# Attention weights kept as two stored parts, token groups unrolled on TensorE

**Profiler page.** How to read it: one execution, slowest core, us unless ns; L and a number is a source line. 1 busy time by engine, 2 the same in 40 slices (tenths; PEclk the granted TensorE clock), 3 DMA queues, 4 the chain that set the end, 5 groups by cost and what they waited for, 6 DMA issues and landing times.

```text
span 1133.4 us, 20852 instructions
## 1 busy us (share of the span) xinstructions
PE 991.0 (87%) x6536; PEld 911.9 (80%) x6540; DVE 748.4 (66%) x1184; ACT 528.3 (47%) x1006; POOL 697.2 (62%) x542
## 2 busy tenths in 40 slices
PE   6899998979999979989979967789799999999970
PEld 5899997868988768988868966688799999999970
DVE  5744457988757988757998765953165555665536
ACT  4444544434434434534434435513475445664422
POOL 6878776877655867655887657622824543435515
PEclk9999999999999989999999988988989999999995
DMA  5253452212231212231222243000233323233105
GB/s 177 95 171 120 145 188 74 67 51 71 89 109 48 89 64 72 88 109 48 73 81 71 88 143 118 14 1 1 65 107 125 101 86 123 67 125 118 66 20 220
DMA packets 55128, 104.51 MB, mean 92 GB/s; under 512 B 8559, under 2 KB 28563, under 8 KB 52755
## 3 DMA queue, kind: packets, MB, share of 16 engines
q1 hardware_dynamic: 48658, 85.62, 23.5%
q0 software_dynamic: 6400, 17.99, 4.2%
HBM read 81.93 MB, written 23.76 MB: 93 GB/s over the span
## 4 chain that ended last, share of the span: by engine, by line
PE 58%; DVE 14%; issue 13%; POOL 6%; ACT 4%; DMA 3%; DVEq 0%; POOLq 0%; ACTq 0%; SPq 0%
PE proj_ps L636 15%; PE y_ps L823 14%; PE val_ps L648 6%; PE y_ps L679 6%; PE proj_ps L808 5%; PE mixed_ps L670 4%; POOL w_slot L441 2%; PE score_ps L660 2%; POOL sq_sum L521 2%; PE score_ps L808 1%; ACT hid_p L1026 1%; PE mixed_ps L808 1%; PE turn_ps L693 1%; ACT square L923 1%; DMA rows_in<-slot_rows 1%
## 5 line engine op out<-in xcount | busy, mean ns | idle before, releaser
L636 PE MATMUL proj_ps<-x_all,w_slot 128*128 (+1 forms) x1164 | 302.0, 404 | 10.8 <-DVE x_all L1336 9.2
L636 PEld LDWEIGHTS proj_ps<-x_all,w_slot 128*128 128x128 f32 x1164 | 213.5, 192 | 51.1 <-DVE x_all L1336 9.2
L441 POOL TENSOR_TENSOR w_slot<-w_stage,w_slot 128x512 fp32r<-128x512 f32 (+1 forms) x166 | 205.1, 1259 | 3.2 <-ACT w_slot L980 3.2
L823 PE MATMUL y_ps<-w_p,hid_p 128*128 128x256 f32 x1344 | 175.3, 290 | 11.4 <-issue 8.6
L823 PEld LDWEIGHTS y_ps<-w_p,hid_p 128*128 128x128 f32 x1344 | 171.0, 198 | 12.5 <-issue 10.0
L521 POOL TENSOR_TENSOR sq_sum<-sq_sum,square 128x512 f32<-128x512 f32 x64 | 83.6, 1306 | 150.3 <-ACT square L923 148.9
L554 POOL TENSOR_TENSOR w_p<-stage,w_p 128x2048 fp32r<-128x2048 f32 x16 | 74.0, 4627 | 116.9 <-ACT w_p L1040 110.2
L679 PE MATMUL y_ps<-wo,gated 128*128 128x256 f32 (+1 forms) x768 | 110.7, 295 | 18.1 <-POOL gated L524 18.1
L648 PE MATMUL val_ps<-w_slot,x_st 128*128 128x256 f32 x768 | 107.0, 290 | 18.0 <-DVE v_sb L1127 8.5
L679 PEld LDWEIGHTS y_ps<-wo,gated 128*128 128x128 f32 x768 | 101.8, 197 | 25.5 <-POOL gated L524 19.5
L917 ACT ACTIVATE tanh_qk<-proj_ps 128x512 f32<-128x512 f32 x130 | 77.2, 597 | 91.6 <-PE proj_ps L636 91.6
(11 more groups left out here) (208 smaller groups left out, 1708.7 us busy)
## 6 DMA issues: line engine op xcount, KB each, us to landing
w_stage<-in_wp SPq DMA_DIRECT2D x100, 256.0 KB, 3.0
stage<-in_w SPq DMA_DIRECT2D x16, 1024.0 KB, 5.0
w_stage<-in_wp SPq DMA_DIRECT2D x66, 128.0 KB, 2.5
wo_stage<-in_wout SPq DMA_DIRECT2D x33, 256.0 KB, 2.6
slot_rows<-init_row POOLq DMA_DIRECT2D x8, 650.0 KB, 5.8
rows_in<-slot_rows SPq DMA_DIRECT2D x8, 650.0 KB, 4.1
expert_out<-init_row POOLq DMA_DIRECT2D x8, 512.0 KB, 6.1
part<-expert_out SPq DMA_DIRECT2D x8, 512.0 KB, 6.9
```

The costliest lines, as they stand in the source:

```text
L441: g_.tensor_tensor(out=w_slot[1][:, a:b], in0=w_stage[:, a:b], in1=w_slot[0][:, a:b].bitcast(F32), op=ALU.subtract).then_inc(s["w_split"], 1)
L636: m = nc.tensor.matmul(proj_ps[bank][:], w_slot[i][:, a:a + HD], x_all[k][:, c:c + 1, bass.ds(g * GT, GT)].rearrange("p a t -> p (a t)"), ...
L823: nc.tensor.matmul(to, hid[i][:, f, t], w2_p[k][:, f * C:(f + 1) * C], start=(f == i == k == 0), stop=False)
```

**Starting point.**

| what | us |
|---|---|
| median of 3 runs (lowest, highest) | 1133.7 (1127.74, 1134.04) |
| the profiled execution | 1135.06 |
| its span in the trace | 1133.4 |
| TensorE busy in the span | 991.0 (87%) |
| VectorE busy | 748.4 (66%) |
| GpSimd busy | 697.2 (62%) |
| ScalarE busy | 528.3 (47%) |

**Reference program.**

```python
qkv = silu(einsum('bnf,of->bno', x, w_qkv))        # 16 heads x (q, k, v) of 128
...
o_inter = einsum('bhmd,bhde->bhme', qi * q_decay, kv)
qk = einsum('bhmd,bhnd->bhmn', qi, ki) * diag_decay
o_intra = einsum('bhmn,bhne->bhme', qk, vi)
...
out = norm_w * (out * rsqrt(mean(out * out, -1) + EPS))
gate = sigmoid(einsum('bnf,of->bno', x, w_gate))
attn = einsum('bno,fo->bnf', gate * out, w_out)
...
x = layernorm(x + attn)
x = layernorm(x + wkv(w, u, x, ctx))
x = layernorm(x + moe(x))
```

**Patch.** The weights are loaded raw and split in the first group of tokens only. Both parts of each piece, and of the scaled output weights, are then stored to scratch tensors in HBM (`w_parts`, `wo_parts`), and the three later groups load the two parts straight into the buffers that TensorE reads, each piece as soon as its last reader in the pair before is done. TensorE's program for these groups is written out instead of looped over; with fixed addresses the projections of values read the tokens where they lie, and the copy `x_st` of each group's tokens is gone. The projections of q and k that ran ahead into a pair after the last one, whose results nothing reads, are left out, with the weight loads and splits behind them. The fills of the scratch for the experts' slots move from group 0 to group 1, those of the experts' output into the shared expert's stage (after its first eight rests on GpSimd), and eight empty scatters of the first batch are gone. In group 0 ScalarE now waits, before it overwrites a piece, for the store of the piece before.

```diff
+        w_parts = nc.dram_tensor("w_parts", [NP, P, 2, WCOLS], F32).ap()
+        wo_parts = nc.dram_tensor("wo_parts", [NP, P, 2, 2, C], F32).ap()
...
-            x_st = [sb(f"x_st{i}", [P, CC, GT], F32R) for i in range(2)]
-            w_slot = [sb(f"w_slot{i}", [P, WCOLS], F32R) for i in range(2)]
+            w_both = sb("w_both", [P, 2, WCOLS], F32R)
+            w_slot = [w_both[:, i, :] for i in range(2)]
...
+            def store(name, hp):
+
+                a, b = PIECES[name]
+                sp.dma_start(w_parts[hp, :, :, a:b], w_both[:, :, a:b].bitcast(F32)).then_inc(s["st_" + name], 16)
+
...
+            def parts_in(name, hp):
+                a, b = PIECES[name]
+                sp.dma_start(w_both[:, :, a:b].bitcast(F32), w_parts[hp, :, :, a:b]).then_inc(s["in_" + name], 16)
+
...
+            def stores(hp, raw, raw_qk0):
+
+                wait_apart(sp, s["wo_split"], hp + 1, s["sp_waits"])
+                store_wo(hp)
+                if raw:
                     load_wo(hp + 1)
-
-                    for n, (name, ahead) in enumerate((("g0", 1), ("v", 1), ("qk1", 1), ("g1", 1), ("qk0", 2))):
-                        wait_apart(sp, s["w_split"], NPIECE * (g * NP + hp) + n + 2, s["sp_waits"])
-                        piece(name, hp + ahead)
-
-                with sp.Fori(0, NP - 1) as hp:
-                    pieces(hp)
-                if not first:
-                    store_x2T(g - 1)
-                pieces(NP - 1)
-
-            group(0, True)
-            with sp.Fori(1, NG) as g:
+                for n, name in enumerate(("g0", "v", "qk1", "g1")):
+                    wait_apart(sp, s["w_split"], NPIECE * hp + n + 2, s["sp_waits"])
+                    store(name, hp)
+                    if raw:
+                        piece(name, hp + 1)
+                if raw:
+                    wait_apart(sp, s["w_split"], NPIECE * hp + 6, s["sp_waits"])
+                    store("qk0", hp + 1)
+                if raw_qk0:
+                    piece("qk0", hp + 2)
+
+            def in_g0_v_wo(it, hp):
+
+                wait_apart(sp, s["proj0_done"], ONE + 3 * it + 2, s["sp_waits"])
+                parts_in("g0", (hp + 1) % NP)
+                wait_apart(sp, s["val_done"], ONE + 2 * it + 2, s["sp_waits"])
+                parts_in("v", (hp + 1) % NP)
+
+                wo_in((hp + 1) % NP)
+
+            def in_qk1_g1(it, hp):
+
+                wait_apart(sp, s["proj0_done"], ONE + 3 * it + 3, s["sp_waits"])
+                parts_in("qk1", (hp + 1) % NP)
+                wait_apart(sp, s["proj1_done"], ONE + 3 * it + 3, s["sp_waits"])
+                parts_in("g1", (hp + 1) % NP)
+
+            def in_qk0(it, hp):
+
+                wait_apart(sp, s["proj1_done"], ONE + 3 * it + 4, s["sp_waits"])
+                parts_in("qk0", (hp + 2) % NP)
+
+            def group(g, last):
+                mixing_inputs(g - 1)
+                for hp in range(NP):
+                    it = g * NP + hp
+                    if hp == NP - 1:
+                        store_x2T(g - 1)
+                    if not (last and hp == NP - 1):
+                        in_g0_v_wo(it, hp)
+                        in_qk1_g1(it, hp)
+                    if not (last and hp >= NP - 2):
+                        in_qk0(it, hp)
+
+            with sp.Fori(0, NP - 2) as hp:
+                stores(hp, True, True)
+            stores(NP - 2, True, False)
+            sp.wait_ge(s["st_qk0"], 16 * NP)
+            in_qk0(NP - 2, NP - 2)
+            stores(NP - 1, False, False)
+            for name in ("wo", "g0", "v", "qk1", "g1"):
+                sp.wait_ge(s["st_" + name], 16 * NP)
+            in_g0_v_wo(NP - 1, NP - 1)
+            in_qk1_g1(NP - 1, NP - 1)
+            in_qk0(NP - 1, NP - 1)
+            with sp.Fori(1, NG - 1) as g:
                 group(g, False)
+            group(NG - 1, True)
...
                     for i, name in enumerate((("g0", "v"), ("qk1", "g1", "qk0"))[r]):
-                        split_rest(piece_n + 2 * r + i, name)
-                    if r == 0:
+                        if name in split:
+                            split_rest(piece_n + 2 * r + i, name)
+                    if r == 0 and split_out:
                         split_wo(g * NP + hp + 1)
                     mixing(2 * r + 1)
...
             zero_sums(0)
-            pair(0, 0, lambda place: cut_decays(3, slice(2, NH)) if place == 2 else None)
-            fill(0)
-            with pool.Fori(1, NP) as hp:
-                pair(0, hp, lambda place: None)
-                fill(hp)
-
-            pool.wait_ge(s["scattered"], FILLED)
-            pool.wait_ge(s["combined"], FILLED)
-            with pool.Fori(1, NG) as g:
+            pair(0, 0, lambda place: cut_decays(3, slice(2, NH)) if place == 2 else None, PIECES, True)
+            with pool.Fori(1, NP - 2) as hp:
+                pair(0, hp, lambda place: None, PIECES, True)
+            pair(0, NP - 2, lambda place: None, ("g0", "v", "qk1", "g1"), True)
+            pair(0, NP - 1, lambda place: None)
+
+            def group(g, first_batch):
                 for hp in range(NP):
                     def step(place):
-                        mixing(g - 1, PLACES * hp + place)
+                        mixing(g - 1, PLACES * hp + place, first_batch)
                         if hp == place == 0:
 
                             wait_apart(pool, s["ms_done"], ONE + g, waits)
                             zero_sums(g)
+                        if first_batch and place in (1, 3) and hp < NP // 2:
+                            fill_slots(2 * hp + place // 2)
                     pair(g, hp, step)
+
+            group(1, True)
+            with pool.Fori(2, NG) as g:
+                group(g, False)
...
             mix_steps("ms", "stats1")
             shared_rests(0)
+            for n in range(NP):
+                fill_out(n)
...
-                                         x_all[k][:, c:c + 1, bass.ds(g * GT, GT)].rearrange("p a t -> p (a t)"),
+                                         x_all[k][:, c, g * GT:(g + 1) * GT],
...
-            def values(it, h):
+            def values(it, g, h):
 
                 pe.wait_ge(s["val_free"], ONE + 2 * it + h)
                 for b in range(GB // 2):
                     for n, (c, i, k) in enumerate(products):
                         a = PIECES["v"][0] + c * 2 * HD
-                        t = (h * GB // 2 + b) * T
-                        m = nc.tensor.matmul(val_ps[:, b, :], x_st[k][:, c, t:t + T], w_slot[i][:, a:a + 2 * HD],
+                        t = g * GT + (h * GB // 2 + b) * T
+                        m = nc.tensor.matmul(val_ps[:, b, :], x_all[k][:, c, t:t + T], w_slot[i][:, a:a + 2 * HD],
                                              start=(n == 0), stop=(n == len(products) - 1))
                 m.then_inc(s["val_done"], 1)
...
+            def weights(name, it, loaded):
+
+                if loaded:
+                    pe.wait_ge(s["in_" + name], 16 * (it - NP + 1))
+                else:
+                    pe.wait_ge(s["w_split"], NPIECE * it + list(PIECES).index(name) + 1)
+
+            def first_qk(it, g, j, loaded):
+                if j == 0:
+                    weights("qk0", it, loaded)
                 project(j, 3 * it, "qk0", g, j)
 
-            def pair(g, hp, last, mixing, first=False, start=False):
+            def pair(g, hp, last, mixing, first=False, start=False, loaded=True):
 
                 it = g * NP + hp
 
-                g_next = (g + 1) % NG if last else g
-                pe.wait_ge(s["w_split"], NPIECE * it + 3)
-                values(it, 0)
+                g_next = g + 1 if last else g
+                weights("v", it, loaded)
+                values(it, g, 0)
                 scores(it, 0)
 
+                weights("g0", it, loaded)
                 project(0, 3 * it + 1, "g0", g)
                 if not start:
                     outs(it - 1, 1, first)
...
-                first_qk(it + 1, g_next, 0)
-                first_qk(it + 1, g_next, 1)
+                if g_next < NG:
+                    first_qk(it + 1, g_next, 0, loaded or last)
+                    first_qk(it + 1, g_next, 1, loaded or last)
...
+            for g in range(1, NG):
                 for hp in range(NP):
                     pair(g, hp, hp == NP - 1, lambda place: mixing(g - 1, PLACES * hp + place), first=(hp == 0))
...
-            def split_lead(name, n):
+            def split_lead(name, n, stored=True):
 
                 a, b = PIECES[name]
                 act.wait_ge(s["w_" + name], 16 * n)
+                if stored:
+                    act.wait_ge(s["st_" + name], 16 * (n - 1))
                 nc.scalar.copy(w_slot[0][:, a:b], w_stage[:, a:b]).then_inc(s["w_lead"], 1)
 
...
-            def stationary(g):
-
-                for i in range(2):
-                    v.tensor_copy(x_st[i][:], x_all[i][:, :, bass.ds(g * GT, GT)].bitcast(F32)).then_inc(s["x_st_done"], 1)
-
```

(112 more changed lines are left out.)

56 lines of the change are left out of this document (28 added, 28 removed).

**Effect.** Run time went down by 4.4%.

The changed kernel takes 1082.47 us (median of 4 runs, 1078.46 to 1085.43) against 1132.7 us for the kernel before (4 runs): a ratio of 0.9562, 95% interval 0.9518 to 0.9605, 50 us less. The profiled execution of the changed kernel, 1078.46 us with a span of 1076.7 us, is the fastest of its four, and that of the kernel before, 1135.06 us, was slower than its four timed ones, so the two spans differ by 56.7 us.

A forecast was written before the change was run, and what follows sets the result against it. The prediction took TensorE to bound attention wherever its operands are ready. Its terms, 20 + 10 + 5 + 5 - 3 = 37 us less, gave 1097 us, in a range from 1072 to 1119.

The forecast's parts named there:

- TensorE as the limit wherever its operands are ready: In attention TensorE bounds the kernel when operands are ready: busy throughout from 60 to 160 us, 658 matmuls in 100 us.
- About 65 us as the most to be had in the three groups: Later three groups: waits and slower matmuls take about 21 us in each 160, some 65 us, the most recoverable there.
- 20 us from waits for GpSimd: Three later groups: TensorE's 22 us of waits behind GpSimd, for gated values and split weights, go nearly whole, 20 us.
- Half of the 20 us of waits for VectorE: Three later groups: 10 of TensorE's 20 us behind VectorE go, as mixing keeps VectorE busy for 124.74 of 160 us.
- 5 us of slower issue: Three later groups: 5 us expected back from slower issue.
- 5 us from the twelve needless matmuls at the end: On the path to the last gate, leaving these out gives at most 12 x 0.404 us, say 5.
- 3 us lost to the moved fills and the wait for the stores: Eight GpSimd fills in the shared expert's stage cost about 2 us; group 1's wait for the last stores 1 us.
- loads of both parts that land late: Strongest slower case: these hold TensorE 2 us in each of 24 pairs, stores delay group 0; ends near 1148 us.
- The rivals for the cause: Theories in the experiments against GpSimd's load: TensorE's own program (loop, run-time addresses, copied tokens), or ScalarE's copies, held the groups up.

**Why the prediction was right, and where a size in it was off.**

Main cause. The change took 50 us off (1132.7 to 1082.5), and 41 of them come back when GpSimd's six subtractions per pair alone are put back into the three later groups, on data that nothing uses (1123.8 us). They did not cost this much by holding weights back: before the change TensorE waited for split weights for only 5.6 us in those groups. With the subtractions put back, two ways show in the trace.

- VectorE is delayed. While GpSimd works through such a chain, operations of VectorE that read two SBUF tiles, or scale or clip one, take longer, though not all of them. One of 128x1024, a minimum, took 5.7 us with the subtractions and 0.7 without, while one that reads PSUM took 684 and 683 ns. VectorE works in order, so the operation of attention behind it came late. TensorE's waits for VectorE's values and masked scores rose from 7.6 to 21.1 us.
- GpSimd itself is late, the more so where VectorE stood in its way. TensorE's waits for its rest of the gated values rose from 4.8 to 20.5 us, the longest 3.9.

Behind such a wait TensorE's clock was granted at half for a time (0.50): in the kernel before, TensorE ran dry for 3.3 us behind VectorE, and then twelve matmuls took 2.93 us in place of 1.60.

The runs bear on the two ways so far. GpSimd held in the changed kernel for about the subtractions' mean length, without touching a tile, cost 7 us (1089.2), and lengthened some of VectorE's operations too. With that hold and 24 added sums per group on VectorE, spread evenly, the kernel took 1098.8 us. With the same hold and the same sums put before the steps that the subtractions had lengthened, it took 1123.9. So VectorE's delay in one piece, with that hold, is enough for the whole price. That the total is the same as with the subtractions themselves is in part chance, as the waits divide otherwise (7.8 us for the gated values in place of 20.5, 27.6 for VectorE in place of 21.1). That the subtractions were the cause is shown; the share of each way is not.

The Trainium skill, in SBUF — State Buffer, section "Who interferes with whom", says that GpSimd shares one pair of SBUF ports with VectorE, that VectorE contends in its two-port modes, and when it reads two inputs from SBUF while GpSimd reads SBUF too, and that the one that starts second is blocked for the other's whole instruction. The trace agrees on which operations grow (the minimum from 0.72 to 5.74 us, a difference of two SBUF tiles from 1.2 to 5.0, PSUM readers not at all). It agrees on the length for short ones: with the subtractions back, three operations of 128x256 in a row each ended 0.14 or 0.15 us behind the end of one GpSimd instruction. It differs for the long minimum, which stood through five of GpSimd's instructions in a row, not one; the measurement decides.

Point by point:

- TensorE as the limit wherever its operands are ready: right. In the changed kernel it is busy for 149 of the 152 us of groups 1 and 2, VectorE for 110.
- About 65 us as the most to be had in the three groups: it held; 53.1 came.
- 20 us from waits for GpSimd: 16.2 came (waits for it in the three groups fell from 21.0 to 4.8 us).
- Half of the 20 us of waits for VectorE, as VectorE stays busy with mixing: the step that failed in its reason. 14.4 of 22.0 us went (to 7.6), because VectorE did not stay as busy: 401 us before in the three groups, 329 after. Some 39 us of that are operations that the change took away; the other 33 are operations that became shorter. The prediction took their lengths as fixed; they depended on GpSimd.
- 5 us of slower issue, a term with no row behind it: the most mis-sized one. The waits on issue alone gave 4.8 us; TensorE's busy time fell by another 17.5 us, of which the twelve needless matmuls are 3.0 at the full clock. No run takes the other 14.5 us apart, but the granted clock fits them: 0.97 in the mean before is half clock for some 6% of the 507 us, and matmuls in that time would lose about 15 us by estimate; after the change it was 1.00.
- 5 us from the twelve needless matmuls at the end, at 0.404 us each: mis-sized. Matmuls overlap, and in the trace before these twelve took 3.00 us in a row. From the start of the last score matmuls to that of the last twelve on the output weights, waits included, it was 8.3 us before and 6.5 after. Leaving them out was not run by itself.
- 3 us lost to the moved fills and the wait for the stores: not seen. All behind attention took 3.6 us less, for which no run gives a cause, and the end of group 0 stood at 165.9 us against 165.8.
- At the worst, loads of both parts that land late: not met. 512 KB landed in 4.5 us at the median, and no wait of TensorE in the three groups is put down to a DMA.

The terms for the groups were 20 + 10 + 5 = 35 us and measured 16.2 + 14.4 + 4.8 + 17.5 = 52.9 (the twelve matmuls among the 17.5, and in two profiled executions 57 us apart where the medians are 50). So the sum fell 13 us short (37 against 50), by VectorE's term and by the clock. The time lay within the range from 1072 to 1119, in part by luck: that GpSimd's work lengthens VectorE's was no part of the prediction. The rivals for the cause fell: ScalarE's copies put back alone left 1083.7 us, the loop on TensorE with its copied tokens 1084.5. Unrolling alone, on the kernel before, gave 1125.8, about what the changed kernel takes with the subtractions back (1123.8).

The Trainium skill, in TensorE: Matmul & The Clock Gate, "Part 1: The HAM clock gate (the "warmup" mystery)", says that the clock is granted at one of two levels, 1.2 or 2.4 GHz. The stretch behind the 3.33 us wait agrees, with 0.50 of full speed.

**What to carry to other kernels.**

Price GpSimd's work also by what it does to VectorE, and not by GpSimd's own busy share alone: compare the mean length of one VectorE operation on SBUF with that of the same one where GpSimd is idle. A late VectorE costs most in one piece in front of an operation on the critical path; the same load spread over the pairs cost about a third in the groups (17 against 47 us, each with GpSimd held as well). And a wait of TensorE like the one of 3.33 us here has a second price behind it, in matmuls at half clock, which stands in no row of waits but in busy time and granted clock.

**What the runs showed of the hardware that was not expected.**

- VectorE's minimum over 128x1024, when it met a chain of GpSimd instructions issued back to back, did not get in between them: 5.72 us in place of 0.72, until the chain's end. Four operations of 128x256 in a row did get in, about one behind each instruction of GpSimd, and took 3.77 us.
- It goes the other way too: two of GpSimd's subtractions that began while VectorE ran a scan took 4.00 us, where the same two took 2.37 elsewhere.
- 512 KB loads and stores at 150 to 230 GB/s in attention (82 in the later groups before) caused no wait of TensorE in the three groups, though a store of 512 KB beside them took 5.3 us to land in place of 2.6 at the median.
- Loops of 15 and of 9 semaphore steps on GpSimd left it idle for 5.57 and 3.58 us, which makes 0.33 us per step.
